# A graph network's kernel: edge sorts with bin totals in PSUM, blanking stores on SP's queue, scatters moved to another stage, shorter filler matmuls and loops written out

## The chip, the core and the metric

One core of a Trainium2 chip runs the whole program in one launch. The metric is the device time of one execution in microseconds (us). Smaller is better.

## What is computed

The reference is a residual network of four layers on N = 3125 nodes of D = 256 numbers and 53125 edges (50000 random ones in both directions and a loop at each node). Each layer is a graph step and a dense step, each behind a layer norm:

```python
edge_index = jnp.stack([src, dst])
x = x + _L0_gnn_ref(_layernorm(x), edge_index, ...)       # GIN, two rounds: h + sum of h[src] by dst, then two linear maps
x = x + _L0_ffn_ref(_layernorm(x)[None], ...)[0]          # attention of all nodes through 64 slices, 8 heads
x = x + _L1_gnn_ref(_layernorm(x), edge_index, ...)       # graph attention, 4 heads
x = x + _L1_ffn_ref(_layernorm(x)[None], ...)[0]          # 8 experts, two for a node
x = x + _L2_gnn_ref(_layernorm(x), edge_index, edge_attr_64, ...)   # message of an edge with its attributes, GRU
x = x + _L2_ffn_ref(_layernorm(x)[None], ...)[0]          # 32 experts, one for a node
x = x + _L3_gnn_ref(_layernorm(x), ..., src, dst, edge_type_8)      # relations: t[edge type, src] summed by dst
x = x + _L3_ffn_ref(_layernorm(x)[None], ...)[0]          # 6 experts, two for a node
```

The parts that the change touches most are the sums over edges, `segment_sum(x[src], dst)`.

## The kernel before

The nodes lie in 25 tiles (NT) of 128 partitions; x stays in SBUF as `m.X`. The edges lie in 416 columns (ET) of 128. `build` calls the parts one after the other, and each part consists of stages (`Stage`): a block with one program per engine, its own semaphores, and a barrier at the end. Inside a stage the engines run against each other by semaphores only; loops over tiles are hardware loops (`Fori`) over five turns of U = 5 tiles.

`constants` loads x by SP's queue and waits for it, while GpSimd and VectorE build identity, triangular and counting matrices.

`sort_slots` runs twice, first by source node, then by target. It gives each edge a slot in an order sorted by the tile of its node: 25 bins, each rounded up to whole columns of 128. It loads the key columns (L310 to L313) and waits; L350 compares the keys with each of the 25 bins and counts (with an accumulator); TensorE sums the counts over partitions; short steps on 25 numbers give each bin's start; then for each bin TensorE makes, in PSUM, the totals of all columns (L338) and the running count down the partitions (L339), and VectorE scans the totals along the columns from the bin's start (L374), subtracts (L376) and copies the result into the slots where the edge is in the bin (L378). Meanwhile GpSimd fills the edge records in HBM with blanks (`blank_records`, 15 MB) during the first sort, and the rows of a second table with zeros (`blank_rows`, 9 MB) during the second, and waits for these stores.

`place_edges` puts sources, targets and types of the edges in their slots, one column at a time: ScalarE makes a step (L423), VectorE two scaled one-hot matrices (L450, L452), TensorE two matmuls into two banks that gather all columns (L480). ScalarE and VectorE wait for the semaphore `used`, which TensorE gives, to reuse a ring of R buffers. Beside this, SP loads the edges' attributes in groups of eight columns, and GpSimd sends each group to its sorted place in HBM, by eight indirect scatters (L511) in `send_groups`: here 20 groups of 52 (EARLY), in a ring of four. The expert stage (L1941 on) sends the other groups; the records are first read by the edge messages of the third layer.

`aggregate` runs three times (twice in `gin`, once in `relations`). For each of 440 columns of sorted edges GpSimd gathers 128 rows (L654) into a ring of 32; TensorE issues BEFORE = 4 filler matmuls of zeros (L666) and the one that sums the rows by target (L669); VectorE adds the PSUM result to the node's tile (L696) and makes the one-hot matrices (L125).

`slice_attention`'s main stage runs over the 25 tiles: TensorE scores a tile (L1140), VectorE takes maximum, difference and normalisation (L1168 to L1179), ScalarE the exponential and copies, TensorE the products. SP loads three weights at its start; GpSimd writes five small constants and has nothing else to do there.

Of the kernel before, what the change touches and what calls it, by code (L numbers as in the profile page):

```python
# [25 lines left out]
P = 128  # L26
# [9 lines left out]
Q = 4  # L36
# [12 lines left out]
RING = 4  # L49
EARLY = 20  # L50
# [127 lines left out]
def setup_memory(nc, ctx):  # L178
# [18 lines left out]
    m.upto = sb("upto", [P, P])  # L197
    m.ones = sb("ones", [P, P])
# [18 lines left out]
    m.notafterb = sb("notafterb", [P, P], BF16)  # L217
    m.iotah = sb("iotah", [P, WP], F16)
    m.zerow = sb("zerow", [P, WP], BF16)
    m.AF = m.AGG[:].rearrange("p t d -> p (t d)")  # L220
    m.rec2 = nc.dram_tensor("rec2", (P * WP, EA + 4), F32).ap()
# [9 lines left out]
def constants(nc, m, x):  # L231

    with Stage(nc) as st:
        pool_step, loaded = st.sem("pool_step"), st.sem("loaded")
        block = st.block()

        @block.sync
        def _(sp):
            sp.dma_start(m.X[:], x.rearrange("(t p) d -> p t d", p=P)).then_inc(loaded, 16)
            sp.wait_ge(loaded, 16)  # L240

        @block.gpsimd
        def _(pool):
# [7 lines left out]
            for out, op, sign in ((m.ident, ALU.is_equal, 1), (m.upto, ALU.is_ge, 1)):  # L251
                c.step(g.affine_select(out=out[:], in_=m.ones[:], compare_op=op, fill=0.0, base=0,
                                       pattern=[[-sign, P]], channel_multiplier=sign))
# [6 lines left out]
        @block.vector  # L260
        def _(dve):
            dve.wait_ge(pool_step, 6)
            nc.vector.tensor_copy(m.onesb[:], m.ones[:])
            nc.vector.tensor_copy(m.notafterb[:], m.upto[:])
            nc.vector.memset(m.zerow[:], 0.0)
            nc.vector.tensor_copy(m.identb[:], m.ident[:])
            nc.vector.memset(m.zerob[:], 0.0)


def sort_slots(nc, m, keys, other, etype, by_source):  # L270

    tn = m.tn2 if by_source else m.tn1
    TRASH = float(WT * P)
# [8 lines left out]
    keyi = take(ET).bitcast(I32)  # L282
    lo_i = take(ET).bitcast(I32)
    hi_i = take(ET).bitcast(I32)
    othi = take(ET).bitcast(I32)
    ty_i = take(ET).bitcast(I32)
# [4 lines left out]
    incl = take(2 * ET, 2, ET)  # L291
    place = take(2 * ET, 2, ET)
# [3 lines left out]
    counts, tiles, first, start128 = take(NT), take(NT), take(NT), take(NT)  # L296
    tiles_i = take(NT).bitcast(I32)
    diagonal, start = take(NT), take(1)
    started = take(WP)

    with Stage(nc) as st:
        loaded, dstep, binned, counted, totalled, based = (
            st.sem(s) for s in ("loaded", "dstep", "binned", "counted", "totalled", "based"))
        compared, started_up, prefixed, read, initial, blanked, stored = (
            st.sem(s) for s in ("compared", "started_up", "prefixed", "read", "initial", "blanked", "stored"))
        block = st.block()

        @block.sync
        def _(sp):
            sp.dma_start(keyi, keys).then_inc(loaded, 16)  # L310
            sp.dma_start(othi, other).then_inc(loaded, 16)
            if not by_source:
                sp.dma_start(ty_i, etype).then_inc(loaded, 16)  # L313

        @block.gpsimd
        def _(pool):
            nc.gpsimd.memset(ones, 1.0).then_inc(initial, 1)
            nc.gpsimd.iota(slot, [[0, ET]], base=WT * P, channel_multiplier=1,
                           allow_small_or_imprecise_dtypes=True).then_inc(initial, 1)
            pool.wait_ge(initial, 2)  # L320
            if by_source:
                blank_records(nc, pool, m, m.WS, blanked, stored)
            else:
                blank_rows(nc, pool, m, m.WS, blanked, stored)

        @block.tensor
        def _(pe):
            pe.wait_ge(binned, NT)
            nc.tensor.matmul(m.PS[:, 0, 0:NT], m.ones[:], counts, start=True, stop=True).then_inc(counted, 1)
            pe.wait_ge(compared, 1)  # L330
            nc.tensor.matmul(m.PS[0:1, 1, 0:WP], m.ones[0:NT, 0:1], started[0:NT, :], start=True,
                             stop=True).then_inc(started_up, 1)
            pe.wait_ge(totalled, 1)
            for b in range(NT):
                h = b % 4
                if b >= 4:
                    pe.wait_ge(read, b - 3)
                nc.tensor.matmul(m.PS[:, h, 0:ET], m.onesb[:], oh[:, b, :], start=True, stop=True)  # L338
                nc.tensor.matmul(m.PS[:, 4 + h, 0:ET], m.notafterb[:], oh[:, b, :], start=True,  # L339
                                 stop=True).then_inc(prefixed, 1)  # L340

        @block.vector
        def _(dve):
            v, c = nc.vector, Chain(dve, dstep)
            dve.wait_ge(loaded, 32 if by_source else 48)
            c.step(v.tensor_scalar(hi_i, keyi, 7, None, ALU.arith_shift_right))
            c.step(v.tensor_scalar(lo_i, keyi, 127, None, ALU.bitwise_and))
            c.step(v.tensor_copy(hib, hi_i))
            for b in range(NT):
                v.tensor_scalar(oh[:, b, :], hib, float(b), 0.0, ALU.is_equal, ALU.add,  # L350
                                accum_out=counts[:, b:b + 1]).then_inc(binned, 1)
            v.tensor_copy(lo[:], lo_i)
            v.tensor_copy(oth[:], othi)
            if not by_source:
                v.tensor_copy(m.type_e, ty_i)
            dve.wait_ge(counted, 1)
            c.step(v.tensor_scalar(tiles, m.PS[:, 0, 0:NT], float(P - 1), None, ALU.add))
            c.step(v.tensor_copy(tiles_i, tiles))
            c.step(v.tensor_scalar(tiles_i, tiles_i, 7, None, ALU.arith_shift_right))
            c.step(v.tensor_copy(tiles, tiles_i))  # L360
            c.step(v.tensor_tensor_scan(first, m.ones[:, 0:NT], tiles, 0.0, ALU.mult, ALU.add))
# [2667 lines left out]
```

## Time and profile before

| what | us |
|---|---|
| median of three runs | 7442.55 |
| lowest and highest | 7434.61, 7443.3 |
| the profiled execution | 7451.59 |
| its span in the trace | 7449.9 |
| TensorE busy in it | 5203.0 (70%) |
| VectorE busy | 3445.5 (46%) |
| GpSimd busy | 3385.3 (45%) |
| ScalarE busy | 1678.4 (23%) |

The mean granted clock of TensorE is 0.82 of its full speed. The busy shares are means over some 75 stages with different limits, so a change has to be read in the stages that it touches. In the rows, PE is TensorE, DVE VectorE, ACT ScalarE, POOL GpSimd and SP the engine that only issues transfers; "remote" is a wait for a semaphore that another engine had to give.

### The profile page before, as it was taken

The numbers are of one execution on the slowest core, as the hardware profiler recorded it, in microseconds if no ns is written. First come the engines' busy times: TensorE is split into PE (matmuls) and PEld (weight loads), VectorE is DVE, ScalarE is ACT, GpSimd is POOL, SyncE is SP. The second block draws the span as 40 slices with busy tenths as digits, with TensorE's granted clock in tenths as the row PEclk, the third lists the DMA queues.
The fourth block names the chain that finished last, engine by engine and source line by source line (L and its number), as shares of the span: only waits on it lengthen the run. The fifth ranks groups of instructions, "written<-read, shape, count | busy, mean of one in ns | idle before, by whom it ended". The sixth has DMA issues, their size and how long they took to land. (4 is left out here: it accounts for less than half of the span.)

```text
span 7449.9 us, 85236 instructions
## 1 busy us (share of the span) xinstructions
PE 5203.0 (70%) x22797; PEld 3455.9 (46%) x22798; DVE 3445.5 (46%) x8081; ACT 1678.4 (23%) x4063; POOL 3385.3 (45%) x3530
## 2 busy tenths in 40 slices
PE   2275777677768668877776299479998459677645
PEld 0012555445543423335554188467885234455434
DVE  7276333433354556666666111356665541333412
ACT  0274000200022257751112122123333111000011
POOL 1622666266610056657772455346660120666322
PEclk6587888888888779987777599789999779788777
DMA  3101333233310000013331277233331133333245
GB/s 152 50 9 44 88 90 91 57 90 90 89 29 11 15 8 2 2 36 90 91 91 31 94 221 223 84 97 102 104 104 24 41 102 135 90 91 89 50 133 171
DMA packets 403012, 598.34 MB, mean 80 GB/s; under 512 B 131055, under 2 KB 305712, under 8 KB 401648
## 3 DMA queue, kind: packets, MB, share of 16 engines
q0 software_dynamic: 147584, 361.63, 17.7%
q1 hardware_dynamic: 255088, 232.69, 10.4%
q8 instruction: 152, 2.49, 0.1%
q14 instruction: 188, 1.53, 0.1%
HBM read 472.89 MB, written 121.17 MB: 80 GB/s over the span
## 5 line engine op out<-in xcount | busy, mean ns | idle before, releaser
L654 POOL DMA_INDIRECT wide<-table,src x880 | 883.4, 1004 | 791.6 <-ACTq L94 388.5
L666 PE MATMUL ps<-zerow,zerob 128*128 128x256 bf16 x5280 | 961.5, 298 | 353.8 <-issue 300.7
L696 DVE TENSOR_TENSOR sums<-sums,ps 128x256 f32 x1320 | 555.3, 421 | 1263.6 <-PE ps L669 756.8
L669 PE MATMUL ps<-wide 128*128 128x256 f32 x2640 | 942.9, 432 | 176.7 <-issue 163.0
L666 PEld LDWEIGHTS ps<-zerow,zerob 128*128 128x128 bf16 x5280 | 551.7, 106 | 742.0 <-issue 496.3
L654 POOL DMA_INDIRECT wide<-table_rel,rel x440 | 439.9, 1000 | 422.6 <-ACTq L94 218.7
L669 PEld LDWEIGHTS ps<-wide 128*128 128x128 f32 x2640 | 470.5, 216 | 289.2 <-issue 249.0
L1587 POOL DMA_INDIRECT wide<-table_gat,src x440 | 470.6, 1069 | 216.8 <-issue 121.9
L2200 POOL DMA_INDIRECT work<-table,work x440 | 442.3, 1005 | 266.0 <-issue 117.6
L1475 POOL DMA_INDIRECT work<-table_max,src x440 | 439.1, 998 | 198.9 <-issue 125.9
L1494 PE MATMUL ps<-wide,work 128*128 128x512 f32 x880 | 489.2, 640 | 0.0
L1618 PE MATMUL ps<-wide,work 128*128 128x260 f32 x880 | 317.1, 502 | 126.4 <-issue 77.2
L1456 ACT ACTIVATE wide<-ident,work 128x128 f32<-128x128 f32 x1320 | 397.5, 386 | 20.7 <-DMA work<-table_max,src 18.1
L615 PE MATMUL ps<-ident,work 128*128 128x128 f32 x650 | 113.0, 336 | 369.4 <-ACT work L604 366.5
L480 PE MATMUL ps<-wide 128*128 128x441 f16 x832 | 244.0, 384 | 168.3 <-ACT wide L423 113.2
L604 ACT COPY work<-sums 128x256 f32 x100 | 32.6, 402 | 1375.1 <-PEq L608 1374.7
L511 POOL DMA_INDIRECT rec<-sums,record x256 | 248.4, 970 | 201.2 <-DMA sums<-in_edge_attr 128.4
L1523 DVE TENSOR_REDUCE work<-ps 128x16 f32<-128x2048 f32 x110 | 251.8, 2290 | 190.1 <-remote 127.0
L2228 PE MATMUL ps<-wide 128*128 x880 | 274.0, 394 | 48.5 <-DVE work L2266 44.1
L1618 PEld LDWEIGHTS ps<-wide,work 128*128 128x128 f32 x880 | 188.0, 239 | 205.7 <-issue 138.7
L1492 PE MATMUL ps<-identb,work 128*128 128x512 bf16 x440 | 180.1, 409 | 147.3 <-issue 102.6
L423 ACT ACTIVATE wide<-iotah,wide 128x441 f16<-128x441 f16 x416 | 237.2, 651 | 174.1 <-remote 126.6
(432 smaller groups left out, 9296.2 us busy)
## 6 DMA issues: line engine op xcount, KB each, us to landing
wide<-in_L_ffn_W SPq DMA_DIRECT2D x64, 1024.0 KB
wide<-in_L_ffn_expert_w SPq DMA_DIRECT2D x90, 256.0 KB
table_rel<-wide SPq DMA_DIRECT2D x20, 1024.0 KB
work<-rows_in SPq DMA_DIRECT2D x62, 256.0 KB
rows_out<-work SPq DMA_DIRECT2D x62, 256.0 KB
work<-rec SPq DMA_DIRECT2D x110, 136.0 KB
wide<-table,src POOLq DMA_INDIRECT x880
rec<-work POOLq DMA_DIRECT2D x6, 2176.0 KB
```

Source lines behind the costliest of these rows:

```text
L654: nc.gpsimd.indirect_dma_start(rows[:, w % RT, :], None, table, bass.IndirectOffsetOnAxis(ap=index[:, w:w + 1], axis=0)).then_inc(gathered ...
L666: nc.tensor.matmul(m.PS[:, w % (2 * Q), 0:D], m.zerob[:, 0:P], m.zerow[:, 0:D], start=True, stop=True)
L669: nc.tensor.matmul(m.PS[:, w % (2 * Q), 0:D], S[:, w % RT, :], rows[:, w % RT, :], start=True, stop=True).then_inc(summed, 1)
L696: v.tensor_tensor(at, at, m.PS[:, s, 0:D], ALU.add).then_inc(added, 1)
L1456: nc.scalar.mul(diag[:, k * Q + s, h, :], m.ident[:], rows[:, u * Q + s, h:h + 1])
L1475: nc.gpsimd.indirect_dma_start(rows[:, q, :], None, m.table_max, bass.IndirectOffsetOnAxis(ap=m.src1[:, w:w + 1], axis=0)).then_inc(gather ...
L1494: mm = nc.tensor.matmul(at, S[:, k * Q + s, :], diag[:, k * Q + s].rearrange("p h e -> p (h e)"), start=False, stop=True)
L1523: v.reduce_max(top[:, half * Q:(half + 1) * Q, :], m.PS[:, half * Q:(half + 1) * Q, :].rearrange("p s (h e) -> p s h e", h=H), AX).then_in ...
L1587: nc.gpsimd.indirect_dma_start(rows[:, q, :], None, m.table_gat, bass.IndirectOffsetOnAxis(ap=m.src1[:, w:w + 1], axis=0)).then_inc(gather ...
L1618: te.matmul(m.PS[:, 4 + s, 0:RW], S[:, u * Q + s, :], rows[:, u * Q + s, :], start=True, stop=True).then_inc(summed, 1)
L2200: nc.gpsimd.indirect_dma_start(rows[:, k, 0:D], None, m.table, bass.IndirectOffsetOnAxis(ap=idx[:, u * Q + s:u * Q + s + 1], axis=0)).then ...
L2228: te.matmul(at, ST[:, k, :], tile_at(by_src, tiles[s]), start=True, stop=False)
```

## The change

1. `constants`: x is loaded by ScalarE's queue and first waited for in the first layer norm; SP's queue loads the three key columns for both sorts. VectorE makes a few more constants (`binsel`, `beforeb`, blank and zero sources for stores).
2. `sort_slots`: the 25 bin totals are accumulated by 25 matmuls in one PSUM tile of 25 partitions; one scan on these 25 partitions replaces 25 scans of 128; the base of each bin and column is split into two bf16 parts, and a second matmul adds it to the running count in PSUM, so that per bin VectorE is left with one predicated copy from PSUM. The blanking stores go to SP's queue, 28 and 11 of them, and GpSimd waits for them only before its first scatter.
3. `place_edges` sends 8 groups (PLACED) instead of 20; the other 12 are sent in `slice_attention`'s main stage, in a ring of two.
4. `aggregate`: 2 filler matmuls of 440 columns instead of 4 of 256.
5. The `Fori` loops over the tiles are written out.

```diff
+PLACED = 8
 EARLY = 20
@@ constants
-            sp.dma_start(m.X[:], x.rearrange("(t p) d -> p t d", p=P)).then_inc(loaded, 16)
-            sp.wait_ge(loaded, 16)
+            for k in range(3):
+                sp.dma_start(m.keys[k], columns[k]).then_inc(m.keys_loaded, 16)
+        @block.scalar
+        def _(act):
+            act.dma_start(m.X[:], x.rearrange("(t p) d -> p t d", p=P)).then_inc(m.x_loaded, 16)
...
@@ sort_slots
+            if by_source:
+                r = m.rec2.rearrange("(p w) c -> p w c", p=P)
+                step = BLANK // 4
+                for w in range(0, WP, step):
+                    width = min(step, WP - w)
+                    sp.dma_start(r[:, w:w + width, :], m.blank[:, 0:width, :]).then_inc(m.rec_blanked, 16)
+            else:
+                r = m.rows_in.rearrange("(b p x) d -> b p (x d)", p=P, x=6)
+                for b in range((ROWS + 2 * P) // (P * 6)):
+                    sp.dma_start(r[b], m.zeros).then_inc(m.rows_blanked, 16)
...
-            if by_source:
-                blank_records(nc, pool, m, m.WS, blanked, stored)
-            else:
-                blank_rows(nc, pool, m, m.WS, blanked, stored)
...
+            for b in range(NT):
+                pe.wait_ge(binned, b + 1)
+                nc.tensor.matmul(m.PS[0:NT, 4, 0:ET], m.binsel[:, NT - 1 - b:2 * NT - 1 - b], oh[:, b, :],
+                                 start=(b == 0), stop=(b == NT - 1)).then_inc(totalled, 1)
...
-                nc.tensor.matmul(m.PS[:, h, 0:ET], m.onesb[:], oh[:, b, :], start=True, stop=True)
-                nc.tensor.matmul(m.PS[:, 4 + h, 0:ET], m.notafterb[:], oh[:, b, :], start=True,
-                                 stop=True).then_inc(prefixed, 1)
+                nc.tensor.matmul(m.PS[:, h, 0:ET], m.beforeb[:], oh[:, b, :], start=True, stop=False)
+                nc.tensor.matmul(m.PS[:, h, 0:ET], pick[0:2 * LOW, b, :], parts[0:2 * LOW, :], start=False, stop=True
+                                 ).then_inc(prefixed, 1)
...
-                v.tensor_scalar(oh[:, b, :], hib, float(b), 0.0, ALU.is_equal, ALU.add,
-                                accum_out=counts[:, b:b + 1]).then_inc(binned, 1)
+                v.tensor_scalar(oh[:, b, :], hib, float(b), None, ALU.is_equal).then_inc(binned, 1)
...
+            c.step(v.tensor_tensor_scan(incl[0:NT, :], ones[0:NT, :], count, 0.0, ALU.mult, ALU.add))
...
+            v.tensor_copy(parts[0:NT, :], high_i[0:NT, :]).then_inc(split, 1)
+            v.tensor_copy(parts[LOW:LOW + NT, :], rest_i[0:NT, :]).then_inc(based, 1)
...
-                c.step(v.tensor_tensor_scan(incl[:, u, :], ones, m.PS[:, h, 0:ET], start128[:, b:b + 1], ALU.mult,
-                                            ALU.add))
-                c.step(v.tensor_tensor(place[:, u, :], incl[:, u, :], m.PS[:, 4 + h, 0:ET], ALU.subtract))
+                c.step(v.copy_predicated(slot, oh[:, b, :].bitcast(mybir.dt.uint16), m.PS[:, b % 4, 0:ET]))
                 dve.sem_inc(read, 1)
-                c.step(v.copy_predicated(slot, oh[:, b, :].bitcast(mybir.dt.uint16), place[:, u, :]))
@@ place_edges
-            send_groups(nc, pool, m, records, range(EARLY), arrived, sent, filled)
+            pool.wait_ge(m.rec_blanked, 16 * -(-WP // (BLANK // 4)))
+            pool.wait_ge(m.rows_blanked, 16 * ((ROWS + 2 * P) // (P * 6)))
+            send_groups(nc, pool, m, records, range(PLACED), arrived, sent, filled)
@@ layernorm (and so in every stage with a loop over the tiles)
+            if ready is not None:
+                dve.wait_ge(ready, 16)
-            with dve.Fori(0, NT // U) as i:
+            for i in range(NT // U):
@@ aggregate
-        BEFORE = 4
+        BEFORE = 2
...
-                    nc.tensor.matmul(m.PS[:, w % (2 * Q), 0:D], m.zerob[:, 0:P], m.zerow[:, 0:D], start=True,
+                    nc.tensor.matmul(m.PS[:, w % (2 * Q), 0:WT], m.zerob[:, 0:P], m.zerow[:, 0:WT], start=True,
@@ slice_attention, main stage
             sp.wait_ge(loaded, 48)
+            for n in range(EARLY - PLACED):
+                if n >= 2:
+                    sp.wait_ge(sent[n % 2], n // 2 * 16 * SG)
+                load_group(sp, a["edge_attr_64"], records, PLACED + n, n % 2, arrived)
+            for u in range(2):
+                sp.wait_ge(sent[u], (EARLY - PLACED) // 2 * 16 * SG)
...
             ins.then_inc(oned, 1)
+            send_groups(nc, pool, m, records, range(PLACED, EARLY), arrived, sent, filled)
```

## Rows read from the trace of the kernel before

**Rows 1.** The table by stage: window, its length, each engine's busy us, clock, DMA.

```profile
0.00:13.20 13.20, 0.00 (x0) 0.01 (x1) 0.98 (x6) 0.02 (x1) 2.51 (x12) 1.00 0.77 248
13.20:105.10 91.90, 22.99 (x54) 4.34 (x54) 78.73 (x148) 0.00 (x0) 8.90 (x11) 0.67 0.41 172
105.10:195.70 90.60, 23.08 (x54) 4.36 (x54) 76.60 (x147) 0.00 (x0) 8.03 (x14) 0.52 0.26 103
195.70:616.70 421.00, 245.27 (x836) 57.11 (x836) 226.94 (x847) 238.44 (x417) 163.94 (x201) 0.73 0.10 26
693.60:1360.00 666.40, 502.52 (x2640) 336.01 (x2640) 245.11 (x495) 0.00 (x0) 442.53 (x440) 0.83 0.32 87
...
2254.10:2424.70 170.60, 150.37 (x458) 69.22 (x458) 79.84 (x150) 55.66 (x105) 0.23 (x5) 0.93 0.02 5
```

**Rows 2.** Groups by line, VectorE, first sort: count, busy us, mean ns, idle.

```profile
L374 DVE TENSOR_TENSOR_SCAN wide<-wide,ps 128x416 f32<-128x416 f32 x25 | 27.0, 1080 | 2.0 <-PE ps L339 1.1
L378 DVE COPY_PREDICATED normed<-sums,wide 128x416 f32<-128x416 uint16 x25 | 15.6, 625 | 3.8 <-DVE wide L376 3.7
L376 DVE TENSOR_TENSOR wide<-wide,ps 128x416 f32<-128x416 f32 x25 | 14.7, 587 | 0.9
L350 DVE TENSOR_SCALAR_CACHE_REDUCE sums<-wide 128x416 bf16<-128x416 bf16 x25 | 12.7, 580 | 0.0
```

**Rows 3.** The same for TensorE in the first sort.

```profile
L339 PE MATMUL ps<-sums,notafterb 128*128 128x416 bf16 x25 | 13.6, 542 | 0.0
```

**Rows 4.** Windows of the placing stage, and of the blanking stores (116 to 128).

```profile
207.00:426.60 219.60, 59.89 (x146) 10.32 (x144) 37.02 (x135) 45.53 (x70) 158.29 (x193) 0.52 0.16 44
...
196.70:291.50 94.80, 35.13 (x98) 8.36 (x98) 26.28 (x100) 30.86 (x49) 69.06 (x86) 0.55 0.23 58
...
116.00:128.00 12.00, 1.68 (x4) 0.58 (x4) 10.58 (x45) 0.00 (x0) 0.00 (x0) 0.50 1.02 416
426.60:607.30 180.70, 173.64 (x651) 42.49 (x652) 174.36 (x660) 180.67 (x327) 0.00 (x0) 0.99 0.00 1
```

**Rows 5.** Waits in the placing stage, 207 to 426.6: us, times, longest.

```profile
DVE wide L450 <- remote: 126.4, 35, 5.8
```

**Rows 6.** Timeline where the sends of the placing stage end: start, us.

```profile
421.62 0.97 POOL L511 DMA_INDIRECT rec<-work,record  x1 [0.30 <-issue]
...
426.63 1.77 ACT L423 ACTIVATE wide<-iotah,wide 128x441 f16<-128x441 f16 x3 [4.24 <-remote]
```

**Rows 7.** Timeline, first VectorE instruction of the second sort.

```profile
109.65 0.38 DVE L346 TENSOR_SCALAR wide<-wide 128x416 int32<-128x416 int32 x1 [5.17 <-DMA wide<-in_edge_type_cols]
```

**Rows 8.** Groups by line, GpSimd, the placing stage.

```profile
L511 POOL DMA_INDIRECT rec<-work,record x160 | 155.5, 972 | 58.4 <-issue 51.3 <-POOL work L506 4.0 <-DMA work<-in_edge_attr 3.1
```

**Rows 9.** Timeline, first VectorE instruction of the attention's tiles.

```profile
2266.53 0.69 DVE L1168 TENSOR_REDUCE normed<-ps 128x8 f32<-128x512 f32 x1 [12.99 <-PE ps L1140]
```

**Rows 10.** Groups by line, VectorE, placing: until 426.6, and after.

```profile
L450 DVE TENSOR_SCALAR wide<-iotah,normed,wide 128x128 f16<-128x128 f16 x86 | 28.5, 331 | 178.3 <-remote 126.4 <-PE ps L480 31.9 <-issue 19.9
...
L450 DVE TENSOR_SCALAR wide<-iotah,normed,wide 128x128 f16<-128x128 f16 x330 | 103.3, 313 | 9.5 <-remote 4.4
```

**Rows 11.** Timeline of the expert stage around the end of a run of sends.

```profile
4314.09 0.97 POOL L511 DMA_INDIRECT rec<-sums,record  x1 [0.30 <-issue]
...
4316.72 1.28 ACT L1990 ACT_TABLE_LOAD   x1 [11.43 <-PE ps L1963]
```

**Rows 12.** Groups by line, GpSimd, the first neighbour sum (693.6 to 1360).

```profile
L654 POOL DMA_INDIRECT wide<-table,src x440 | 442.5, 1006 | 472.6 <-ACTq L94 272.0 <-issue 100.5 <-PE ps L669 60.7
```

**Rows 13.** Timeline, TensorE, two turns of the first neighbour sum.

```profile
1010.51 0.60 PE L669 MATMUL ps<-wide 128*128 128x256 f32 x2
...
1011.38 0.60 PE L669 MATMUL ps<-wide 128*128 128x256 f32 x2
```

**Rows 14.** Timeline, VectorE, the layer norm after the placing.

```profile
626.58 1.73 DVE L561 BATCH_NORM_STATS2 work<-residual  x5 [0.53 <-DVE work L561]
628.52 1.76 DVE L566 BATCH_NORM_AGGREGATE work<-work 128x2 f32<-128x6 f32 x25 [0.21 <-DVE work L561]
```

More of the change, by code:

```diff
@@ L599, in _ @@
         def _(act):
-            with act.Fori(0, NT // U) as i:
+            for i in range(NT // U):
                 for s in range(U):
@@ L608, in _ @@
             pe.sem_inc(turned, U)
-            with pe.Fori(0, NT // U) as i:
+            for i in range(NT // U):
                 for s in range(U):
@@ L621, in _ @@
             dve.sem_inc(ps_used, U)
-            with dve.Fori(0, NT // U) as i:
+            for i in range(NT // U):
                 for s in range(U):
@@ L744, in _ @@
         def _(act):
-            with act.Fori(0, NT // U) as i:
+            for i in range(NT // U):
                 for s in range(U):
@@ L831, in _ @@
         def _(act):
-            with act.Fori(0, NT // U) as i:
+            for i in range(NT // U):
                 for s in range(U):
@@ L843, in _ @@
             pe.sem_inc(turned, U)
-            with pe.Fori(0, NT // U) as i:
+            for i in range(NT // U):
                 for s in range(U):
@@ L855, in _ @@
             dve.sem_inc(taken, U)
-            with dve.Fori(0, NT // U) as i:
+            for i in range(NT // U):
                 for s in range(U):
@@ L919, in _ @@
         def _(act):
-            with act.Fori(0, NT // U) as i:
+            for i in range(NT // U):
                 for s in range(U):
@@ L932, in _ @@
             pe.wait_ge(loaded, 32)
-            with pe.Fori(0, NT // U) as i:
+            for i in range(NT // U):
                 for s in range(U):
@@ L946, in _ @@
             dve.wait_ge(loaded, 32)
-            with dve.Fori(0, NT // U) as i:
+            for i in range(NT // U):
                 for s in range(U):
@@ L1160, in _ @@
             dve.sem_inc(kept, U)
-            with dve.Fori(0, NT // U) as i:
+            for i in range(NT // U):
                 for s in range(U):
@@ L1291, in _ @@
         def _(act):
-            with act.Fori(0, NT // U) as i:
+            for i in range(NT // U):
                 for s in range(U):
@@ L1403, in _ @@
             pe.wait_ge(loaded, 48)
-            with pe.Fori(0, NT // U) as i:
+            for i in range(NT // U):
                 for s in range(U):
@@ L2342, in _ @@
                 stage(s, s)
-            with act.Fori(0, NT // U - 1) as i:
+            for i in range(NT // U - 1):
                 body(i, False)
@@ L2351, in _ @@
             pe.wait_ge(loaded, 64)
-            with pe.Fori(0, NT // U) as i:
+            for i in range(NT // U):
                 for s in range(U):
@@ L2685, in _ @@
             pe.sem_inc(made, 2 * U)
-            with pe.Fori(0, NT // U) as i:
+            for i in range(NT // U):
                 for s in range(U):
```

196 lines of the change are left out of this document (112 added, 84 removed).

## The prediction

> **What bounds the kernel now.** The kernel is a chain of stages with a barrier after each, so I read it stage by stage. First the table by stage [rows 1]: no engine is busy throughout, and each stage has its own limit. The two sorts (13.2 to 105.1 and 105.1 to 195.7) have VectorE busy for about 77 of 91 us each; placing the edges takes 421 us with nothing over 60% busy; the three neighbour sums (one is shown, the other two are like it) have TensorE and GpSimd both loaded; the slice attention's main stage has GpSimd idle. Then, inside the stages: groups by line for the sort [rows 2, 3], windows of the placing stage before and after GpSimd's sends end [rows 4], its waits [rows 5], and the timeline at the moment the sends end [rows 6]. The windows of the placing are the view to look at longest: while GpSimd sends, a pair of matmuls (one column of 128 edges) takes 219.60 / 73 = 3.0 us at clock 0.52; afterwards 330 columns take 180.7 us, 0.547 us each, at clock 0.99 [rows 4]. The placing is therefore slow because of GpSimd's scatters, and not because of its own work.
>
> **Constants and sorts.** Before, the first stage lasts 13.2 us with VectorE busy 0.98 and GpSimd 2.51 of them [rows 1]: the rest is the wait for x. Now nobody waits there; GpSimd's chain with one more select and VectorE's casts and memsets fit in about 5 us, the key columns come in beside x. I take 5 for the stage and 7.5 for the first sort's first instruction; bounds 5 and 16.
>
> A sort spends, per bin, a scan of 1080 ns, a subtraction of 587 and a predicated copy of 625 [rows 2], 2.5 us with the small gaps, times 25. What stays per bin is the copy, now read from PSUM; 625 ns plus a hand-over (the old copy waited 3.8 / 25 = 0.15 for its own) makes about 0.75, x 25 = 18.7 us. The two matmuls of a bin lie beside it if they stay under that: modelled at 542 ns each at the low clock [rows 3] they'd be 1.08 us, but back to back they pipeline, so I keep 0.75 and take 1.08 (8 us more per sort) as the upper bound. The compare loses its accumulator (580 ns before); I take 0.37 each, as in the shortest steps of this width [rows 7], 9.2 us for 25 of them, the bin totals' matmuls running beside them. Then, estimated from the scan's 1080 and steps of 380 to 590 ns [rows 2, 7]: head 1.3, one scan and a dozen steps on 25 partitions, most of them one element wide, 6, the tail of casts 3.4. Sum 1.3 + 9.2 + 6 + 18.7 + 3.4 = 38.6 us per sort, where the stages took 91.9 and 90.6 with their ends [rows 1]. The second sort also drops its key load, a wait of 5.17 us less some 1 of stage change [rows 7]. So the placing starts at 7.5 + 38.6 + 1 + 38.6 + 1.5 = 87.2 instead of 196.7, where the old stage's work begins: **-109 us** (bounds -83, with matmul-bound bins and a late start, to -118).
>
> The blanking stores move from GpSimd's queue to SP's, 39 of them, and nobody waits for them until GpSimd starts to place. At the 416 GB/s of the old blanking [rows 4] their 24 MB take some 58 us; the second part is issued when the second sort begins, near 47, and lands near 70, before 87. Hidden by the sorts; without that cover only GpSimd would start late, a few us at the placing.
>
> **Placing.** GpSimd's 160 scatters keep it busy 163.9 us in the stage with its small copies [rows 1] and idle between them 58.4 [rows 8]: 222.3 / 20 = 11.1 us per group of eight. With 8 groups instead of 20 the sends end 89 us after the stage begins, where the old run was at 291.5: 98 matmuls, 49 columns, had been done there [rows 4]. The other 367 columns at 0.547 take 201 us and end at 492.5 against 607.3: **-114 us** (bounds -105 to -118: the pace of single columns under the sends varies). SP's loads for these groups go with them.
>
> **Slice attention.** The 96 scatters come back here, in a ring of two groups. SP loads them behind its three weight loads; GpSimd, idle in this stage before [rows 1], sends for 12 x 11.1 = 133 us less overlap at the ends, say 128. Queued behind SP's waits is nothing of this stage. The stage's own pace is (2424.7 - 2266.5) / 25 = 6.33 us per tile [rows 1, 9] with 458 / 25 = 18 matmuls in each. The question is whether GpSimd's sends slow these as they slow the placing. What do they slow? Not VectorE's instructions: 331 ns while GpSimd sends, 313 after [rows 10]. Not GpSimd: 972 ns per issue throughout [rows 8]. What is late is the release that TensorE gives: VectorE waits 126.4 us for a semaphore whose giver had long finished, up to 5.8 us at a time [rows 5], and everything comes loose at 426.63 [rows 6], some 4 us after the last scatter is issued. The same is seen in the expert stage, where ScalarE waits 11.43 us for a TensorE result and starts only 1.7 us after the last send of GpSimd's run has ended [rows 11]. The attention passes between TensorE, ScalarE and VectorE at every step, so I let it crawl at the placing's pace: 219.60 / 146 = 1.50 us per matmul, 18 x 1.50 = 27 us a tile. In 128 us it makes 4.7 tiles, worth 4.7 x 6.33 = 30 us: **+98 us** (bounds 0, if it doesn't care, and +105, if it stands still but for the ends of the ring).
>
> The Trainium skill says (SBUF — State Buffer, "Who interferes with whom") that only the port pair shared by VectorE and GpSimd is contended for, as an exclusive lock, and that TensorE and ScalarE wait for nobody. By it the cost would be in VectorE's or GpSimd's own instructions, and the attention, whose VectorE reads mostly from PSUM, would hide the sends. The rows above, 331 against 313 ns, don't show such a lock, and the release that is late is TensorE's; it remains as rival B.
>
> **Neighbour sums, three times.** A turn is one gather: GpSimd's floor is (442.5 + 100.5) / 440 = 1.234 us [rows 12], the stage takes 666.4 / 440 = 1.515 at mean clock 0.83 [rows 1]. TensorE's turn at full clock is 0.87 us, half of it four filler matmuls of 256 columns [rows 13]. So neither a full-speed TensorE nor GpSimd explains 1.515; TensorE with clock, 0.87 / 0.83 = 1.05, and stalls on top (a factor 1.445) does, with GpSimd held by a full ring. Two fillers of 440 columns are 880 columns in place of 1024: 0.061 us less at full clock, 0.074 at 0.83, 32 us per stage. The stalls could shrink with the number of instructions too (then to the floor, -124), or grow because GpSimd pauses less (then 0), as the placing, where it never pauses, is the slowest of all. I take -30 each, near the columns alone: **-90 us** (bounds 0 to -372).
>
> **Loops written out.** In the layer norm VectorE's gap between turns is 0.57 us where the next instruction without a branch waits 0.21 [rows 14]: 0.36 x 4.5, 1.6 us in each of nine, -14. Stages bound by TensorE run without gaps over the turns, so the rest I put at -6: **-20 us** (bounds -5 to -45).
>
> **Sum.** -109 - 114 + 98 - 90 - 20 = -235. The profiled execution took 7451.6 (span 7449.9), so 7216.6; it lies 9 us above the median of the runs, 7442.55, which gives **7208 us**. A measurement here tells a change of about 0.2%, 15 us, from none.
>
> **Rivals.**
> A, the forecast: sends cost in the attention nearly what they take, sums gain little. 7208, own range 7130 to 7280. Chance 0.55.
> B, the attention hides the sends: -98 more, 7110. For it: the attention's TensorE is the busy engine there (150 of 171 us), not in lockstep with a ring; against it the expert stage's row. Chance 0.2.
> C, the sums reach GpSimd's floor, since TensorE issues 3 instructions a turn instead of 5: -124 each in place of -30, 6926. For it the stalls' size; against it that GpSimd without pauses seems to be what causes them. Chance 0.1.
> D, the other side: with fewer fillers TensorE's clock sinks in the sums. The stage's mean is 0.83 now. At clock c a turn would be 0.81 / c x 1.445. The other parts gain 145 us, 48 per sum, so the kernel gets slower once a turn costs 1.515 + 0.110 = 1.625, at c = 0.72; at 0.68 it's 1.72, +91 each, 7571. For it: placing runs at 0.52 with too little TensorE work; against it: almost as many filler columns remain, in fewer, longer matmuls. Chance 0.07.
> E, the placing doesn't speed up, because the late releases are of its own making: then -114 falls away and the attention's +98 too, 7224. Chance 0.03, hardly told apart by time alone.
> The remaining 0.05 are mixtures.
>
> **Numbers.** The range must leave out C and D and take in A, B and half-ways between B and C: 7040 to 7310. Faster by over 0.2%: A, B, C, E and most mixtures, 0.92; within 0.2%: 0.02; slower: 0.06.
>
> **What would show it.** Right: a placing stage that begins near 87 and lasts some 297 us, of which about 200 at clock 1; sorts of about 39 us with VectorE's predicated copy about 0.75 apart; an attention stage of about 270 us in which ScalarE's and VectorE's waits for TensorE grow while GpSimd sends and end with them; sums of about 636 us each. Wrong: an attention stage near 171 (B); sums at 545 (C) or over 715 with a granted clock under 0.72 (D); a bin's turn in the sort near 1.1 us, TensorE-bound; SP's blanking stores still running when GpSimd wants to send.

## The result, and the profile after

The changed kernel takes 7230.42 us (median of 8 runs, 7217.12 to 7246.12), the one before 7441.54 in the same rounds. The ratio is 0.9723, 95% interval 0.971 to 0.9736; one of the eight runs before took 13914.37 us and is left out of it. The forecast was 7208 in a range of 7040 to 7310. The profiled execution has a span of 7222.8 us, 227 less than the profiled execution before, which lay 10 us above its median, as this one lies 6 below.

The table by stage of the changed kernel (window, its length, then each engine's busy us and the granted clock) answers to [rows 1]; the last row is the third neighbour sum together with the 7.7 us stage just ahead of it, and so is every third length of a sum in the experiments:

```profile
0.00:5.00 5.00, 0.00 (x0) 0.01 (x1) 3.27 (x14) 0.02 (x1) 2.75 (x13) 1.00 0.59 186
5.00:49.20 44.20, 31.47 (x79) 8.29 (x79) 29.89 (x76) 7.01 (x3) 4.36 (x4) 0.69 1.03 403
49.20:92.60 43.40, 31.52 (x79) 8.35 (x79) 32.00 (x75) 5.72 (x2) 4.37 (x4) 0.58 0.52 213
92.60:398.30 305.70, 231.14 (x836) 56.71 (x836) 225.78 (x847) 233.09 (x416) 65.79 (x81) 0.85 0.06 15
470.20:1129.90 659.70, 439.49 (x1760) 268.47 (x1760) 244.73 (x495) 0.00 (x0) 442.30 (x440) 0.80 0.33 88
1218.60:1877.20 658.60, 451.50 (x1760) 276.27 (x1760) 245.00 (x495) 0.00 (x0) 441.21 (x440) 0.79 0.33 88
2007.90:2260.60 252.70, 151.48 (x458) 71.74 (x458) 79.90 (x150) 50.38 (x101) 98.50 (x126) 0.80 0.11 30
6130.60:6791.10 660.50, 451.77 (x1760) 274.02 (x1760) 250.57 (x496) 0.00 (x0) 440.08 (x440) 0.80 0.33 88
```

Set beside the old stages, taken from one barrier to the next, this gives the whole difference:

| part | forecast | measured in the traces |
|---|---|---|
| constants and two sorts | -109 | -103 (-8.2, -47.7, -47.3) |
| placing | -114 | -115 |
| attention's main stage | +98 | +82 |
| three neighbour sums | -90 | -30 (-6.7, -6.9, -16.8) |
| loops, all other stages but four | -20 | -54 (nine layer norms -34) |
| four gather stages not edited | 0 | -7 |
| sum | -235 | -227 |

The gather stages differ from profile to profile: the edge messages, the longest of them, take 703 to 731 us in the profiles after the change, though no experiment edits them.

**Sorts.** Groups by line in the first sort (count, busy us, mean ns, idle before): the predicated copy costs what it did in [rows 2], and the compare fell from 580 to 258 ns, but each copy now waits 7.9 / 25 = 0.32 us for TensorE.

```profile
L414 DVE COPY_PREDICATED normed<-sums,ps 128x416 f32<-128x416 uint16 x25 | 15.5, 619 | 7.9 <-PE ps L375 7.9
L389 DVE TENSOR_SCALAR sums<-wide 128x416 bf16<-128x416 bf16 x25 | 4.5, 258 | 0.0
```

The timeline of the same sort, VectorE: a bin's turn is 23.62 - 22.70 = 0.92 us.

```profile
22.70 0.62 DVE L414 COPY_PREDICATED normed<-sums,ps 128x416 f32<-128x416 uint16 x1 [0.68 <-PE ps L375]
23.62 0.62 DVE L414 COPY_PREDICATED normed<-sums,ps 128x416 f32<-128x416 uint16 x1 [0.30 <-PE ps L375]
```

**Placing.** The timeline where its 8 groups end answers to [rows 6]: the last scatter is issued at 182.17, ScalarE gets its next release 5.5 us later, and then 23 in a row come without a gap.

```profile
182.17 1.00 POOL L554 DMA_INDIRECT rec<-work,record  x1 [0.31 <-issue]
...
187.65 12.83 ACT L462 ACTIVATE wide<-iotah,wide 128x441 f16<-128x441 f16 x23 [4.96 <-remote]
```

**Attention.** Windows of 20 us of its main stage. GpSimd sends from 2018.96 to 2148. The first 20 us are undisturbed; from 2080 to 2100 not one instruction of TensorE, VectorE or ScalarE starts; after 2160 all is as before.

```profile
2020.00:2040.00 20.00, 20.00 (x62) 9.01 (x60) 9.44 (x18) 5.26 (x11) 15.13 (x18) 1.00 0.14 39
2040.00:2060.00 20.00, 5.05 (x15) 2.65 (x14) 6.15 (x12) 2.36 (x4) 14.93 (x18) 0.64 0.20 53
...
2080.00:2100.00 20.00, 0.00 (x0) 0.00 (x0) 0.00 (x0) 0.00 (x0) 15.01 (x19) 0.58 0.19 52
...
2160.00:2180.00 20.00, 18.53 (x58) 8.58 (x58) 10.78 (x20) 5.93 (x13) 0.00 (x0) 1.00 0.00 1
```

The timeline of this hole: TensorE's score of the sixth tile (L1195) is done at 2070.06 + 1.12 = 2071.18 and that of the seventh at 2075.87; VectorE, which waits for the sixth, starts at 2113.03, 42 us after it. (The profile puts its wait down to a transfer, since TensorE had long been done; the instruction waits for TensorE's semaphore, and the trace has the sixth increment of this semaphore at 2113.01 and the seventh at 2141.73, 66 us after its matmul.) Semaphores of the other engines are prompt in the same hole: VectorE's next step ends at 2114.45, and ScalarE starts on its result at 2114.64. The two groups of rows come from VectorE and TensorE:

```profile
2059.55 0.69 DVE L1234 TENSOR_TENSOR work<-work,normed 128x512 f32<-128x512 f32 x1
2113.03 0.69 DVE L1223 TENSOR_REDUCE normed<-ps 128x8 f32<-128x512 f32 x1 [52.79 <-DMA wide<-table,src]
...
2070.06 1.12 PE L1195 MATMUL ps<-sums,ones 1*128 1x512 f32 x2
...
2074.75 1.12 PE L1195 MATMUL ps<-sums,ones 1*128 1x512 f32 x2
2075.80 1.98 PE L1199 MATMUL ps<-sums,work 128*128 128x512 f32 x4
2125.69 2.06 PE L1183 MATMUL ps<-work 128*128 128x129 f32 x8 [47.91 <-issue]
```

**Loops.** VectorE in the layer norm after the placing answers to [rows 14]: 25 statistics in one run of 8.80 us, where five runs of 1.73 stood 2.27 apart.

```profile
398.75 8.80 DVE L606 BATCH_NORM_STATS2 work<-residual 128x6 f32<-128x256 f32 x25 [1.06 <-PEq L97]
407.58 1.76 DVE L611 BATCH_NORM_AGGREGATE work<-work 128x2 f32<-128x6 f32 x25
```

### The profile page after: what moved, and what is told of

Same layout as the page of the kernel before. It is cut to its first block and busy times, and to the rows that moved or that the text cites. A ratio compares the mean times of both kernels' runs of the same rounds, so it can differ in the third digit from the quotient of the medians.

```text
span 7222.8 us, 73624 instructions
## 1 busy us (share of the span) xinstructions
PE 5042.9 (70%) x20207; PEld 3273.7 (45%) x20208; DVE 3353.4 (46%) x7945; ACT 1674.0 (23%) x4060; POOL 3372.6 (47%) x3515
## 3 DMA queue, kind: packets, MB, share of 16 engines
q0 software_dynamic: 144992, 337.62, 17.5%
## 5 line engine op out<-in xcount | busy, mean ns | idle before, releaser
L711 PE MATMUL ps<-zerow,zerob 128*128 128x440 bf16 x2640 | 817.2, 396 | 645.3 <-issue 416.2
L714 PE MATMUL ps<-wide 128*128 128x256 f32 x2640 | 910.7, 430 | 19.1 <-DMA wide<-table,src 7.5
L711 PEld LDWEIGHTS ps<-zerow,zerob 128*128 128x128 bf16 x2640 | 245.4, 104 | 993.8 <-issue 608.5
L714 PEld LDWEIGHTS ps<-wide 128*128 128x128 f32 x2640 | 573.4, 220 | 195.0 <-issue 64.9
L649 ACT COPY work<-sums 128x256 f32<-128x256 f32 x100 | 31.8, 402 | 1359.7 <-PEq L653 1359.6
L1744 DVE TENSOR_TENSOR sums<-sums,ps 128x260 f32 x440 | 186.5, 424 | 174.8 <-DMA work<-table_max,src 88.5
```

The costliest lines, as they stand in the source:

```text
L711: nc.tensor.matmul(m.PS[:, w % (2 * Q), 0:WT], m.zerob[:, 0:P], m.zerow[:, 0:WT], start=True, stop=True)
L714: nc.tensor.matmul(m.PS[:, w % (2 * Q), 0:D], S[:, w % RT, :], rows[:, w % RT, :], start=True, stop=True).then_inc(summed, 1)
```

## The experiments

Executions were spread over several chips, on which the kernel before took 7381 to 7443 us. So totals are compared as ratios to it, and parts by the length of their stage in the profile. Stages that gather vary between these profiles by more than the others: in three profiles in which no sum is edited (those without scatters in the attention, below) the first sum takes 649.2, 651.6 and 652.5 us, in that of the changed kernel 659.7. Differences of under 10 us in a sum are therefore read only between runs on the same chip.

Three theories stood. For the attention: GpSimd's scatters hold TensorE (the forecast), against a lock between GpSimd and VectorE, and against SP's new loads. For the sums: TensorE's stalls shrink or grow with its work, against late releases, against a limit of GpSimd's own. For the loops: the cost of a back edge, 0.36 us as forecast or more.

**The loops alone,** on the kernel before:

```diff
-            with dve.Fori(0, NT // U) as i:
+            for i in range(NT // U):
```

> The kernel before with its loops over the tiles written out, nothing else. Theory (what the stage table of the changed kernel leaves over once sorts, placing, attention and sums are taken out): every back edge costs nearly 1 us, the nine layer norms give 3.8 us each, all loops together about 55 us, so about 7387. Rival, the prediction's own term: 0.36 us at a back edge, about 20 us, so about 7422.

Measured: 7322.01 us, ratio 0.9922 (0.9905 to 0.9938), some 59 us. The profile of this run, windows of a layer norm and of the attention's main stage:

```profile
614.10:631.60 17.50, 0.00 (x0) 0.00 (x0) 16.03 (x68) 6.53 (x12) 0.00 (x0) 0.50 0.00 0
2229.30:2386.60 157.30, 143.41 (x458) 67.36 (x458) 79.85 (x150) 50.06 (x101) 0.23 (x5) 0.97 0.02 6
```

The nine layer norms give 34 us (21.3 to 17.5 each), and the attention, still without sends, falls from 170.6 to 157.3. So the loops are worth nearly three times the forecast, and 13 us of it lay in a stage where the forecast had none.

**The old fillers back** in the changed kernel:

```diff
-        BEFORE = 2
+        BEFORE = 4
-                    nc.tensor.matmul(m.PS[:, w % (2 * Q), 0:WT], m.zerob[:, 0:P], m.zerow[:, 0:WT], start=True,
+                    nc.tensor.matmul(m.PS[:, w % (2 * Q), 0:D], m.zerob[:, 0:P], m.zerow[:, 0:D], start=True,
```

> The changed kernel with four filler matmuls of 256 columns again in the neighbour sums. Theory: the sums are held by TensorE's semaphore releases that come late while GpSimd issues gathers, so the fillers matter little: +7, +7 and +17 us as the stage table has it, about 7260. Rival: the sums gained from the fillers what the prediction said, 90 us, and lost it elsewhere (to the loops or to the state of the clock): then about 7320, or no change at all, 7230.

Measured: 7194.59 us, ratio 0.975 (0.9734 to 0.9767); the sums take 660.5, 662.5 and 669.6. The interval overlaps that of the changed kernel a little; the ratios put the fillers' gain at 20 us, some 7 a sum, as the stage table does for the first two. The run with the loops alone, on the same chip and with the same fillers, has sums of 661.5, 662.4 and 668.1.

**One filler:**

```diff
-        BEFORE = 2
+        BEFORE = 1
```

> The changed kernel with one filler matmul of 440 columns instead of two. Theory of the late releases: TensorE waits for them anyway, each sum stays within 15 us of 659. Rival, TensorE's own work with stalls in proportion: a turn at full clock falls from 0.80 to 0.62 us, the sums by 22%, to about 545 (GpSimd's floor), the kernel to about 6890. Third: the clock sinks with less TensorE work and the sums take over 700 each.

Measured: 7132.65 us, ratio 0.9671 (0.9654 to 0.9687); sums of 651.1, 649.6 and 657.8. Its first sum:

```profile
465.40:1116.50 651.10, 381.92 (x1320) 218.07 (x1320) 245.06 (x495) 0.00 (x0) 441.11 (x440) 0.76 0.33 89
```

Against the run before it, on the same chip, the filler columns of a turn fell from 1024 to 440 and the sums by 9 to 13 us, under 2%; the clock fell from 0.83 to 0.76, and that cost nothing. TensorE's speed isn't what bounds the sum. (Part of the ratio is luck of the attention stage, not edited here: 221 us in this profile, 253 in that of the changed kernel.)

**A quarter of the releases:**

```diff
+        PER = 4
-                    pool.wait_ge(summed, w - RT + 1)
+                    pool.wait_ge(summed, (w - RT) // PER + 1)
-                                 ).then_inc(summed, 1)
+                if w % PER == PER - 1:
+                    mm.then_inc(summed, 1)
-                    dve.wait_ge(summed, w + 1)
+                    dve.wait_ge(summed, w // PER + 1)
```

> The changed kernel with one release by TensorE for every four columns of a neighbour sum instead of one for each; the waits on it count fours. Theory: it is the number of TensorE's semaphore updates that GpSimd's stream of transfers starves (one goes through in some 2 to 5 us while it streams), so a quarter of them lets GpSimd run at 1.24 us a gather: sums of 560 to 600 us, the kernel at 6940 to 7050. Rival: an update is held until GpSimd pauses, however few there are: then the sums stay at 650 to 680, or lose, since buffers come free later.

Measured: 7164.2 us, ratio 0.9705 (0.9688 to 0.9721); sums of 654.7, 651.3 and 659.2. The theory falls: the number of releases is not what counts. The Trainium skill ("TensorE: Matmul & The Clock Gate", "The cost: per-tile semaphore tail") says that where the matmul of every tile increments a semaphore, the increments are written one after another at some 26 ns each; 330 fewer in a sum would be worth about 9 us as an estimate. No run here shows it: the 1 to 7 us by which the stages differ from the changed kernel's lie within what sums that nobody edited differ by. Tens of us for one release, as in the attention, are another thing.

**Attention without scatters, SP's loads kept; then GpSimd busy with copies; then SP storing in GpSimd's place.**

```diff
-            send_groups(nc, pool, m, records, range(PLACED, EARLY), arrived, sent, filled)
```

> The changed kernel without the 96 scatters of the attention stage: SP still loads the 12 groups of edge attributes, GpSimd sends nothing, so these records stay blank in HBM. Theory: the scatters alone hold TensorE's releases, so the attention stage takes 155 to 172 us instead of 253. Rival: SP's loads in packets of 256 bytes are what disturbs: the stage stays above 220 us.

```diff
-            send_groups(nc, pool, m, records, range(PLACED, EARLY), arrived, sent, filled)
+            half = [records[:, u * SG:(u + 1) * SG, :] for u in range(2)]
+            for n in range(96):
+                nc.gpsimd.tensor_copy(half[(n + 1) % 2], half[n % 2]).then_inc(filled, 1)
+                pool.wait_ge(filled, n + 1)
```

> The changed kernel with 96 copies of 128 x 544 from SBUF to SBUF by GpSimd in the attention stage in place of the 96 scatters and their loads, so these records stay blank. Theory: it is the issue of transfers that holds TensorE's releases, not a busy GpSimd: the stage takes 155 to 180 us. Rival, the port pair shared with VectorE: GpSimd's copies hold VectorE's instructions, VectorE's mean durations rise (0.69 us before) and the stage takes over 200 us.

```diff
-            send_groups(nc, pool, m, records, range(PLACED, EARLY), arrived, sent, filled)
+                for k in range(SG):
+                    sp.dma_start(r[:, n * SG + k, 0:EA], records[:, n % 2 * SG + k, 0:EA]).then_inc(sent[n % 2], 16)
```

> The changed kernel with the 96 scatters of the attention stage issued by SP's queue as plain stores of the edge attributes to fixed columns of the same buffer in HBM, so the records are wrong. Theory: what holds TensorE's releases is GpSimd's issuing, so with SP as the issuer the stage takes 155 to 180 us. Rival: the traffic of small packets to HBM itself: the stage stays above 220 us.

The attention's main stage in these three runs, first without scatters:

```profile
1986.20:2143.90 157.70, 143.62 (x458) 67.38 (x458) 79.91 (x150) 50.13 (x101) 0.24 (x5) 0.97 0.11 26
```

With GpSimd copying in SBUF for 66 us:

```profile
1992.20:2150.30 158.10, 143.39 (x458) 67.36 (x458) 82.46 (x150) 50.04 (x101) 66.29 (x101) 0.97 0.02 6
```

With 96 stores by SP:

```profile
1994.50:2151.90 157.40, 143.41 (x458) 67.37 (x458) 79.86 (x150) 50.03 (x101) 0.23 (x5) 0.97 0.20 46
```

All three are 157 to 158 us, so of these only the scatters issued by GpSimd cost, and they cost 253 - 158 = 95 us. Neither the loads, nor stores of the same number, nor a busy GpSimd do. Whether it is GpSimd as the issuer or the indirect addressing isn't separated: in no run does GpSimd issue plain transfers here. The lock of the Trainium skill (SBUF — State Buffer, "Who interferes with whom") can be seen, in its size: under GpSimd's copies VectorE's busy time rises from 79.9 to 82.5 us, 2.6 in all. What is held here is TensorE, which that section lets wait for nobody; the traces above decide.

**More depth in the sums:** TensorE up to 16 columns ahead of VectorE.

```diff
+        BEFORE = 1
+        PER = 8
+        def slot_of(w):
+            return m.PS[:, w // 2 % 8, w % 2 * D:(w % 2 + 1) * D]
-                if w >= 2 * Q:
-                    pe.wait_ge(added, w - 2 * Q + 1)
+                if w >= 16 and w % 2 == 0:
+                    pe.wait_ge(added, w - 16 + 2)
```

> The changed kernel with neighbour sums in which TensorE may run 16 columns ahead of VectorE instead of 8 (two columns in each PSUM bank), gives one release for eight columns, and has one filler matmul of 256 columns. Theory after the run with one release for four columns, which gained only 5 us a sum: a release comes up to some 13 us late while GpSimd streams, however few there are, so depth is what helps: 16 columns ahead cover it, the sums come to 560 to 610 us and the kernel to 0.945 to 0.96 of the one before. Rival: depth does nothing either, the sums stay at 640 to 665, ratio about 0.97.

Measured: 7130.77 us, ratio 0.9653 (0.9637 to 0.9669); sums of 641.9, 641.2 and 653.7, against 649 to 654 for the first two on the same chip without an edit. The rival holds: some 10 us a sum. The timeline of its first sum shows what depth can't cover: GpSimd issues without a pause from 808.78 to 850, and from 828 on single instructions of TensorE stand 2 to 2.8 us apart with nothing to wait for that the profile shows ("issue").

```profile
835.13 0.59 PE L718 MATMUL ps<-wide 128*128 128x256 f32 x1 [2.21 <-issue]
837.24 0.37 PE L716 MATMUL ps<-zerow,zerob 128*128 128x256 bf16 x1 [1.52 <-issue]
840.03 0.59 PE L718 MATMUL ps<-wide 128*128 128x256 f32 x1 [2.42 <-issue]
```

So it is not the releases alone that come late; TensorE's own instructions do too.

**GpSimd tied to TensorE's progress,** first run:

```diff
+        if pace is not None and n:
+            pool.wait_ge(pace[0], pace[1] + pace[2] * n)
-                if w >= RT:
-                    pool.wait_ge(summed, w - RT + 1)
+                if w >= ahead:
+                    pool.wait_ge(summed, w - ahead + 1)
-            send_groups(nc, pool, m, records, range(PLACED), arrived, sent, filled)
+            send_groups(nc, pool, m, records, range(PLACED), arrived, sent, filled, (used, 0, 20))
-            send_groups(nc, pool, m, records, range(PLACED, EARLY), arrived, sent, filled)
+            send_groups(nc, pool, m, records, range(PLACED, EARLY), arrived, sent, filled, (summed, U, 2))
```

> The changed kernel with GpSimd's transfers tied to TensorE's progress. In the three neighbour sums a gather may be at most 6, 10 and 16 columns ahead of TensorE (32 before); in the attention stage group n of the scatters waits until 2n tiles are summed; in the placing group n waits until 20n columns are done. Theory: TensorE starves only when GpSimd issues more than some 16 transfers without a pause, and a pause of a few us heals it, so short leads pay: the attention at 160 to 190 us (without sends 158), the placing at 250 to 280 (306 before), the sums at 570 to 620. Rival: every transfer of GpSimd costs TensorE its share whenever it is issued: then the attention stays at 220 to 260, the placing at 300, the sums at 640 to 660, or above where the short lead leaves gathers late.

Measured: 7060.09 us, ratio 0.949 (0.9465 to 0.9515). Windows of the placing, the first sum and the attention:

```profile
93.30:345.30 252.00, 224.37 (x836) 57.87 (x836) 216.02 (x847) 231.77 (x416) 66.25 (x81) 0.95 0.07 18
417.30:1066.10 648.80, 483.42 (x1760) 239.91 (x1760) 245.88 (x495) 0.00 (x0) 435.75 (x440) 0.93 0.33 89
1935.00:2099.70 164.70, 144.21 (x458) 67.11 (x458) 80.00 (x150) 50.29 (x101) 102.43 (x126) 0.97 0.17 46
```

The same 96 scatters now cost the attention 164.7 - 157.7 = 7 us instead of 95, and the placing is 54 us shorter with its 64. There the theory of the streams holds: what costs is not a scatter but scatters that go on while TensorE is behind. In the sums it fails: leads of 6, 10 and 16 columns give 648.8, 649.0 and 654.5, though TensorE's clock rises to 0.93.

Second run, the attention with half the distance between groups, and a ring of 24 columns in the placing without any tie:

```diff
-    R = SG
+    R = 24
+    PER = 8
-                mm.then_inc(used, 1)
+                if t % PER == PER - 1:
+                    mm.then_inc(used, 1)
+            send_groups(nc, pool, m, records, range(PLACED, EARLY), arrived, sent, filled, (summed, U, 1))
```

> The changed kernel with leads of 8, 12 and 20 columns in the neighbour sums and one filler matmul of 440 columns; in the attention stage group n of the scatters waits until n tiles are summed, half the distance of the run beside it; in the placing nothing is paced, but the ring between ScalarE, VectorE and TensorE is 24 columns deep (8 before) with one release for eight columns. Theory of the streams: the sums at 560 to 610; the attention between the paced run and 250; the placing gains by depth, since a late release is covered: 250 to 280 us. Rival for the placing: TensorE's own instructions stand still while GpSimd streams, and depth gives nothing: 295 to 306.

Measured: 7141.93 us, ratio 0.9609 (0.9584 to 0.9634). Windows of the placing and the attention:

```profile
93.60:395.20 301.60, 232.81 (x836) 58.75 (x836) 197.42 (x847) 230.51 (x416) 65.72 (x81) 0.85 0.06 15
1976.20:2178.30 202.10, 150.82 (x458) 71.04 (x458) 80.07 (x150) 50.28 (x101) 99.58 (x126) 0.87 0.14 37
```

Three times the depth gave the placing 4 us of 306, and placings that nobody edited take 299 to 306: the rival holds, TensorE itself stands still. The looser tie leaves half of the attention's cost. Sums with leads of 8, 12 and 20: 644.0, 644.1 and 654.8.

**The sums taken apart:**

```diff
+            if mode == "tensor alone":
+                return
             for w in range(WT):
+                if mode == "half" and w % 2 == 0:
+                    continue
+                if w >= RT and mode == "gathers alone":
+                    pool.wait_ge(gathered[w % RT], w // RT * 16)
...
+            if mode == "gathers alone":
+                for u in range(RT):
+                    pe.wait_ge(gathered[u], 16 * len(range(u, WT, RT)))
+                return
```

> The changed kernel with its three neighbour sums taken apart. First sum: GpSimd's 440 gathers alone, TensorE and VectorE leave their part out. Second: TensorE and VectorE alone on rows that lie in SBUF, no gathers. Third: every second gather left out, its column takes the rows of its neighbour. Results of the sums are wrong. Theory, the two disturb each other: the gathers alone take 1.257 us each, 553 us and a little; TensorE alone 440 x 0.80, 350 to 400 us at full clock; with half the gathers about 400. Rival: GpSimd's gathers alone already need 640 us, by pauses of their own, and TensorE only waits for them; then half the gathers take 350 to 400 as well, so the first sum decides.

Windows of the three sums: gathers alone, TensorE and VectorE alone, half the gathers (374 us without the stage ahead).

```profile
469.00:1075.10 606.10, 0.00 (x0) 0.00 (x0) 0.00 (x0) 0.00 (x0) 454.36 (x440) 0.50 0.35 95
1173.10:1530.80 357.70, 355.11 (x1760) 252.17 (x1760) 243.30 (x495) 0.00 (x0) 0.00 (x0) 0.99 0.00 1
5778.20:6159.70 381.50, 361.32 (x1760) 254.45 (x1760) 248.94 (x496) 0.00 (x0) 236.19 (x220) 0.96 0.27 76
```

The timeline of GpSimd in the first of them, at 500 and at 1040 us: one gather in 1.26 us, and later in the same sum one in 1.40, with nothing to wait for and nobody else at work.

```profile
500.25 0.95 POOL L705 DMA_INDIRECT wide<-table,src  x1 [0.30 <-issue]
501.51 0.95 POOL L705 DMA_INDIRECT wide<-table,src  x1 [0.30 <-issue]
...
1040.69 1.10 POOL L705 DMA_INDIRECT wide<-table,src  x1 [0.30 <-issue]
1042.09 1.10 POOL L705 DMA_INDIRECT wide<-table,src  x1 [0.30 <-issue]
```

Neither expectation is met in full. The gathers alone take 606 us, not 553 and not 640; TensorE and VectorE alone take 358 at full clock. What makes the gathers go from 1.26 to 1.40 us stays open, and so does how much of a sum's 659 us is GpSimd's own: the slower pace is not what holds the gathers of the changed kernel. In its first sum 346 of the 439 distances between gathers are below 1.30 us, only 8 near 1.40, and 75 above 1.45; these 75 make nearly all of the 82 us that the gathers take beyond 1.257 each. By the pace of most of them GpSimd's own share would be some 553 us, by the run alone 606.

**The gains together:** the ties in placing and attention with the deeper sums.

> The changed kernel with the scatters of the placing and the attention tied to TensorE's progress (20 columns and 2 tiles for a group) and with neighbour sums in which TensorE may run 16 columns ahead, with one release for eight columns and one filler of 256 columns. If the gains of the stages add up: placing 252, attention 165, sums 642 to 654, together about 160 us under the changed kernel; ratio to the kernel before 0.947 to 0.952. Rival: a cooler TensorE after shorter sums costs the stages behind them; ratio 0.955 or more.

Measured: 7059.94 us, ratio 0.9479 (0.9466 to 0.9492) over five rounds; placing 253.3, attention 164.5, sums 649.8, 655.2 and 652.7. It is 2.4% under the changed kernel by the ratios (0.9479 / 0.9723 = 0.975). The first two sums of this run don't keep the 642 and 641 of the run with depth alone, which was on another chip, where the unedited edge messages took 706 us instead of 724; so it isn't shown whether the depth or the chip is the reason. The run with ties alone is its equal, and the ties carry the gain.

## Why the prediction was right, and where it wasn't

The total came out within 22 us of the forecast and the kernel went by case A, but two terms of the sum were mis-sized in opposite directions, the sums by 60 us and the loops by 34; that they nearly cancelled, with 16 us too much for the attention, is luck.

- **Constants and sorts, -109 against -103.** Right in kind. A bin's turn is 0.92 us instead of 0.75: the pair of matmuls does not stay under the copy, and at the granted clock of 0.50 it is the slower of the two, the case that the prediction had as its upper bound, with 1.08. The compare went the other way, 0.18 us apart instead of 0.37. SP's blanking stores were over before GpSimd wanted to send: its first scatter starts as soon as its attributes are there.
- **Placing, -114 against -115.** Right, and so is the reason: the pace changes at the end of the sends, and the stage gets shorter by what the sends that left it had cost. Rival E is out with it.
- **Attention, +98 against +82.** The sends cost 95 us against a stage without them, near the forecast; the other 13 are the loops' gain in this stage, which the sum had not given it. The picture of a steady crawl at 27 us a tile was wrong: the stage runs at full speed for 20 us, then VectorE stands for up to 53 us at a time and TensorE for up to 48. How long it stands is partly chance: with this stage unedited it took 221, 227, 242, 250, 252 and 253 us in six profiles. Rival B, the hidden sends, is ruled out, and with it the lock between GpSimd and VectorE as the cause.
- **Neighbour sums, -90 against -30.** The step that failed is "neither a full-speed TensorE nor GpSimd explains 1.515", and with it the turn as TensorE's work at its clock times 1.445. A sum doesn't grow and shrink with TensorE's work: on one chip it takes 660 to 663 us with 1024 filler columns and 650 to 651 with 440, and without gathers TensorE and VectorE need 358. What sets it is known in part only. GpSimd's floor of 1.234 us was added up from its busy time and the gaps put down to issue; left alone its gathers take 606 / 440 = 1.38, though not at the pace that they have beside TensorE. By that run 50 to 60 us of each sum were to be had; what bounds a sum stays open. Rival C, 545 us a sum, came in no run, with fewer releases, more depth or shorter leads; the best sum has 641 us. Rival D is out: the clock did sink, from 0.83 to 0.80 and in the run with more depth to 0.72, and the sums got shorter all the same.
- **Loops, -20 against -54,** and 13 more in the attention. The step that failed is the price of a back edge, taken from one gap of VectorE in the first loop of a layer norm and one that has no branch. A layer norm lost 3.8 us, not 1.6. Its first loop lost some 2.5: each of its four gaps was 0.53 to 0.57 us and went whole, since the written-out statistics run without any gap, and the loop starts 0.3 us earlier. VectorE's second loop lost 1.0 of its own, and the wait ahead of it 0.4. The forecast also had stages bound by TensorE run without gaps over the turns; the attention's main stage lost 13 us all the same.

## What to carry to other kernels

Where GpSimd issues indirect transfers beside a stage that hangs on TensorE, let it wait for TensorE's progress before each small group; this gave 2.4% here, most of it in the placing (54 us) and the attention (88 us), and costs one wait a group. Moving such work to a stage in which its engine is idle does not make it free, and more buffers between the other engines help little (4 us of 306 in the placing, some 10 of 650 in a sum). Before counting on the floor of an engine that streams transfers, run the stream alone, and see whether it keeps the same pace beside the others: here it did not.

## What the runs showed of the hardware

While GpSimd issues scatters one after another (one in 1.27 us), TensorE goes on for some 13 to 16 of them and then nearly stops. In the attention its semaphore is incremented 42 us after the matmul has ended by the profile (2071.18 to 2113.01), and the next time 66 us after (2075.87 to 2141.73), while VectorE's and ScalarE's are prompt. Beside gathers its instructions stand 2 us and more apart. All comes loose 5.0 to 5.5 us after the last scatter is issued (421.62 to 426.63 in the placing before, 182.17 to 187.65 after). Copies by GpSimd, loads and stores by SP at the same time don't do it. Why TensorE is the one that is held was not found.
